# An attention and feed-forward layer on one core: the second query unit goes chunk by chunk, the first slots are reordered, and the last gate and the last stores are done another way

## Chip, core and metric

One Trainium2 chip, one core of it. The metric is the device time of one execution in microseconds (us). Engines are named as in the profile: PE (TensorE), DVE (VectorE), ACT (ScalarE), POOL (GpSimd) and SP (SyncE, which only issues DMAs here).

## The reference

```
q, k, v = x @ Wq.T, x @ Wk.T, x @ Wv.T         # x: 1024 x 256; 16 q heads, 4 k/v heads of 128
q = q*cos + rotate_half(q)*sin                 # k likewise
qf, kf = elu(q) + 1, elu(k) + 1                # elu(x)+1 = max(min(exp(x),1), x+1)
for s in 0..1023:                              # causal linear attention
    state += k_s v_s^T;  z += k_s
    out_s = (q_s state) / (q_s z + 1e-6)
x1 = layernorm(x + out @ Wo.T)
w1, w3, w2 = ternary(w1), ternary(w3), ternary(w2)      # -s, 0 or s, s = mean|w|
y  = layernorm(x1 + (silu(x1 @ w1.T) * (x1 @ w3.T)) @ w2.T)
```

Everything is float32 to the caller. Large products are done in fp32r with both operands split into a high part and a rest, so that one product is three passes (low*high, high*high, high*low).

## The kernel before, in words

The sequence is four pairs of 256 rows, a pair is two chunks of 128. A *unit* is what one weight piece gives for one pair: unit 0 of a pair is k for its four heads, units 1 to 4 are the four q groups of four heads; `unit(pair, r) = 5*pair + r`. A unit takes this way: PE projects it into PSUM (`project`, L405, 24 matmuls of 256 columns; in the first pair k and the first q by `project_raw`, L381, in plain fp32 from the unsplit weight, chunk by chunk); ACT copies its halves swapped into `by_sin` (`swap_halves`, L692); POOL multiplies that by sin (`times_sin`, L1379); DVE multiplies the projection by cos into `by_cos` (`times_cos`, L962, reads PSUM); DVE adds the two (`rotated`, L969, both inputs in SBUF); ACT takes exp (`exps`, L748); DVE makes the feature (`feature`, L980, both inputs in SBUF). PE may project the next unit only once `times_cos` of the one before has left the bank.

A *slot* n (0 to 31) is one q group on one chunk: `scores` (L477), DVE `mask` (L1047), `attend` (L496, L498, and L502, which makes the update of the state), DVE `normalise` (L1053 to L1063), `turn_attn` (L515, four transposes), the split of the turned result (`split_attn`: ACT L692, DVE L1069), and `out_project` two slots later (L530, 12 matmuls, with the split Wo). On PE a slot is: `scores(n)`, `items(n)` (the projections that this slot has room for), `out_project(n-2)`, transposes, `turn_attn(n-1)`, `attend(n)`. Each q chunk is split again for `scores`: `q_high` on ACT (L692), `q_low` on POOL (L1384; that of slot 0 on DVE, L1039).

Each weight piece is split once: ACT makes the high part (`split_weight`, L692), POOL (L1361) or DVE (L952) subtracts for the rest. `HIGH`, `BY_POOL` and `BY_DVE` say in which order. K, Q0 to Q3 and V are the projection pieces, 6 to 9 are the four parts of Wo. `SLOT` says in which raw buffer a piece lands; 7, 8 and 9 reuse the buffers of three q pieces, so SP loads them only when those are split. SP works through its loads in program order.

The order on each engine is written out by hand: `slot(n)` of every engine lists that engine's work in slot n, and a list of calls ahead of it does the start. In the first pair POOL's slot 0 is `q_low(1)`, `split_weight(Q3)`; slot 1 `q_low(2)`, `times_sin(3)`; slot 2 `q_low(3)`, `times_sin(4)`, `split_weight(7)`; slot 3 `q_low(4)`, `times_sin(5)`, `split_weight(8)`; slot 4 `q_low(5)`, `times_sin(6)`, `split_weight(9)`; slot 5 `q_low(6)`. DVE's slot is `split_attn(n-2)`, `normalise(n-1)`, `mask(n)`, and then unit work.

From slot 26 the feed-forward part starts: `hidden(i)` (L566, 8 matmuls), ACT `tanh` (L815), DVE `silu_part` (L1148) and `make_gate` (L1158), ACT `split_gate` (L692), POOL `gate_low` (L1405), `down(i)` (L584, four matmuls: two halves by high and low). At slot 28 the x1 of pair 2 is turned on PE (`turn_x1`, L540) into the bank of `turn_attn`, and both ACT and DVE read it from there (`split_x1`, L692 and L1098). After slot 31 the last pair does residual, statistics, `power` (POOL, L1394), `make_x1` (DVE, L1092), `turn_x1` and six more `hidden`/`down` pairs. The result leaves by `residual2` (L1174), `stats2` (L1183 to L1188), `power2` (POOL, L1400), `shifts` (L1194), `normalise` on ACT (L828) and, for the last chunk, on DVE (L1352); SP stores the chunks (L363, L365).

Of the kernel before, what the change touches and what calls it, by code (L numbers as in the profile page):

```python
# [44 lines left out]
def build(nc, x_seq, x_t, wq_t, wk_t, wv_t, wo_t, w1_t, w3_t, w2_t, tables, out):  # L45
    with ExitStack() as ctx:
# [323 lines left out]
        def _(pe):  # L370
            def project_raw(u):
                pe.wait_ge(s_xt[0], 16)
                if u:
# [215 lines left out]
            def items(n):  # L589
# [3 lines left out]
                if j == 0:  # L593
# [3 lines left out]
                    else:  # L597
                        turn_k(0, at_ps)
                        turn_k(1, ps[:, 7, :])
                        project(3, 0)  # L600
                        project(3, 1)
                elif j == 1 and pair:
                    project(unit(pair, 4), 0)
                    project(unit(pair, 4), 1)
# [895 lines left out]
```

## Time and profile before

| | us |
|---|---|
| median of 3 runs (280.97 to 283.45) | 280.99 |
| the profiled execution | 280.64 |
| its span in the profile | 278.8 |
| PE busy | 260.6 (93%) |
| DVE busy | 223.8 (80%) |
| ACT busy | 152.2 (55%) |
| POOL busy | 146.1 (52%) |

The profiled execution is 1.84 us longer than its span: what lies ahead of the first record and behind the last. Row times are microseconds from the start of the span. In a timeline row the columns are start, duration, engine, line, operation, what is written and read, shapes, and in brackets how long the engine sat idle before it and who released it.

### The profile page before, as it was taken

The numbers are of one execution on the slowest core, as the hardware profiler recorded it, in microseconds if no ns is written. First come the engines' busy times: TensorE is split into PE (matmuls) and PEld (weight loads), VectorE is DVE, ScalarE is ACT, GpSimd is POOL, SyncE is SP. The second block draws the span as 40 slices with busy tenths as digits, with TensorE's granted clock in tenths as the row PEclk, the third lists the DMA queues.
The fourth block names the chain that finished last, engine by engine and source line by source line (L and its number), as shares of the span: only waits on it lengthen the run. The fifth ranks groups of instructions, "written<-read, shape, count | busy, mean of one in ns | idle before, by whom it ended". The sixth has DMA issues, their size and how long they took to land.

```text
span 278.8 us, 5366 instructions
## 1 busy us (share of the span) xinstructions
PE 260.6 (93%) x2040; PEld 247.7 (89%) x2040; DVE 223.8 (80%) x405; ACT 152.2 (55%) x227; POOL 146.1 (52%) x99
## 2 busy tenths in 40 slices
PE   8988798989999999999999999999999899998990
PEld 8957587978999999999999999999999799997980
DVE  2877979699995879978959699899798678547893
ACT  4687864956473765574734554827334544432652
POOL 0798775994853525519425445395444334223561
PEclk9999999999999999999999999999999999999997
DMA  7962430107200010000000000000000000100012
GB/s 230 339 203 78 133 133 1 41 0 254 86 0 2 0 40 1 2 0 2 1 0 2 1 2 0 4 0 2 0 2 0 0 2 0 41 0 2 1 38 75
DMA packets 9032, 11.99 MB, mean 43 GB/s; under 512 B 518, under 2 KB 6448, under 8 KB 9008
## 3 DMA queue, kind: packets, MB, share of 16 engines
q1 hardware_dynamic: 9008, 11.67, 12.9%
q8 instruction: 16, 0.26, 0.4%
q14 instruction: 8, 0.07, 0.1%
HBM read 10.61 MB, written 1.05 MB: 42 GB/s over the span
## 4 chain that ended last, share of the span: by engine, by line
PE 66%; DVE 8%; POOL 4%; ACT 3%; issue 2%; POOLq 0%; DVEq 0%; ACTq 0%
PE ps L530 14%; PE ps L405 12%; PE ps L496 8%; PE ps L498 8%; PE ps L477 6%; PE ps L566 5%; PE ps L515 4%; PE ps L435 2%; PE ps L584 2%; PE ps L502 2%; POOL by_sin L1379 2%; DVE qf L980 1%; ACT x_all L828 1%; DVE kft L980 1%; POOL q_lo L1384 1%
## 5 line engine op out<-in xcount | busy, mean ns | idle before, releaser
L1384 POOL TENSOR_TENSOR q_lo<-qf,q_hi 128x512 fp32r<-128x512 f32 x31 | 46.9, 1511 | 37.0 <-ACT q_hi L692 37.0
L1379 POOL TENSOR_TENSOR by_sin<-by_sin,cos_sin 128x1024 f32<-128x1024 f32 x18 | 46.0, 2556 | 34.2 <-ACT by_sin L692 34.2
L692 ACT ACTIVATE by_sin<-ps 64x1024 f32<-64x1024 f32 (+1 forms) x40 | 39.1, 978 | 28.2 <-PE ps L405 27.8
L405 PE MATMUL ps<-xc_lo,w_hi 128*128 128x256 f32 x144 | 41.0, 285 | 3.9 <-DVE by_cos L962 1.5
L498 PE MATMUL ps<-state,qf 128*128 128x129 f32 x224 | 43.3, 275 | 0.0
L405 PE MATMUL ps<-xc_hi,w_hi 128*128 128x256 f32 x144 | 40.6, 282 | 0.0
L405 PE MATMUL ps<-xc_hi,w_lo 128*128 128x256 f32 x144 | 40.6, 282 | 0.0
L1405 POOL TENSOR_TENSOR w_hi<-by_cos,w_hi 114x256 fp32r<-114x256 f32 (+1 forms) x24 | 17.4, 738 | 38.8 <-ACT w_hi L692 38.5
L530 PE MATMUL ps<-wo_hi,at_lo 128*128 128x256 f32 x124 | 35.3, 285 | 0.4 <-DVE at_lo L1069 0.4
L962 DVE TENSOR_TENSOR by_cos<-ps,cos_sin 128x1024 f32<-128x1024 f32 x18 | 22.0, 1221 | 16.8 <-ACT by_sin L692 16.7
L530 PE MATMUL ps<-wo_lo,at_hi 128*128 128x256 f32 x124 | 34.8, 281 | 0.0
L530 PE MATMUL ps<-wo_hi,at_hi 128*128 128x256 f32 x124 | 34.7, 280 | 0.0
L498 PEld LDWEIGHTS ps<-state,qf 128*128 128x128 f32 x224 | 34.0, 192 | 0.0
L405 PEld LDWEIGHTS ps<-xc_lo,w_hi 128*128 128x128 f32 x144 | 27.4, 190 | 6.9 <-issue 5.9
L969 DVE SCALAR_TENSOR_TENSOR by_cos<-by_cos,by_sin 128x1024 f32<-128x1024 f32 x18 | 29.2, 1622 | 0.1
L405 PEld LDWEIGHTS ps<-xc_hi,w_hi 128*128 128x128 f32 x144 | 27.4, 191 | 0.9
L405 PEld LDWEIGHTS ps<-xc_hi,w_lo 128*128 128x128 f32 x144 | 27.5, 191 | 0.0
L692 ACT ACTIVATE at_hi<-ps 128x512 fp32r<-128x512 f32 x31 | 18.3, 592 | 15.9 <-PE ps L515 15.8
L1069 DVE TENSOR_TENSOR at_lo<-ps,at_hi 128x512 fp32r<-128x512 f32 x31 | 21.1, 682 | 7.2 <-ACT at_hi L692 7.2
L748 ACT ACTIVATE qf<-by_cos,neg_one 128x1024 f32<-128x1024 f32 x15 | 17.3, 1151 | 17.1 <-PE ps L502 11.3
L496 PE MATMUL ps<-raw,probs 128*128 128x129 f32 x128 | 24.8, 275 | 0.0
L530 PEld LDWEIGHTS ps<-wo_hi,at_lo 128*128 128x128 f32 x124 | 23.6, 191 | 1.0 <-DVE at_lo L1069 0.6
(133 smaller groups left out, 689.7 us busy)
## 6 DMA issues: line engine op xcount, KB each, us to landing
raw_ffn<-wo_t SPq DMA_DIRECT2D x4, 512.0 KB, 3.9
raw_ffn<-wq_t SPq DMA_DIRECT2D x3, 512.0 KB, 9.8
raw_ffn<-w_t SPq DMA_DIRECT2D x2, 682.0 KB, 4.8
xt<-x_t SPq DMA_DIRECT2D x4, 256.0 KB, 5.9
cos_sin<-tables SPq DMA_DIRECT2D x4, 256.0 KB, 4.1
x_all<-x_seq SPq DMA_DIRECT2D x1, 1024.0 KB, 6.4
out<-x_all SPq DMA_DIRECT2D x8, 128.0 KB, 1.7
raw_ffn<-w_t SPq DMA_DIRECT2D x1, 570.0 KB
```

The source lines that it names most:

```text
L405: last = nc.tensor.matmul(dst[:, h, :], wp[:, k, h * P:(h + 1) * P], xp[:, k, :], start=(k == 0 and m == 0), stop=(k == KT - 1 and m == 2))
L496: last = nc.tensor.matmul(o, probs[:, h * P:(h + 1) * P], values, start=True, stop=chunk == 0)
L498: last = nc.tensor.matmul(o, qf[(GROUPS * pair + g) % 2][:, h, c * P:(c + 1) * P], state[:, g, 0:VW], start=False, stop=True)
L530: last = nc.tensor.matmul(y_ps[:, c, :], ap[:, h * P:(h + 1) * P], wp[:, hh, :], start=(hh == 0 and m == 0 and c == 0), stop=(hh == HEADS ...
L692: return nc.scalar.activation(out_ap, in_ap, ACT.Copy)
L748: nc.scalar.activation(dst, by_cos[u % 2][:, :, :], ACT.Exp, bias=neg_one[:, :]).then_inc(a_ex, 1)
L962: nc.vector.tensor_tensor(by_cos[u % 2][:, :, :], unit_ps(u), table(pair, 0), ALU.mult).then_inc(v_cos, 1)
L969: nc.vector.scalar_tensor_tensor(by_cos[u % 2][:, :, :].rearrange(flat), by_cos[u % 2][:, :, :].rearrange(flat), 1.0, by_sin[u % 2][:, :, ...
L1069: nc.vector.tensor_tensor(lo, at_ps, hi.bitcast(F32), ALU.subtract).then_inc(v_al, 1)
L1379: nc.gpsimd.tensor_tensor(by_sin[u % 2][:, :, :], by_sin[u % 2][:, :, :], sin, ALU.mult).then_inc(g_sin, 1)
L1384: nc.gpsimd.tensor_tensor(q_lo[n % 2][:, :, :], qf[(GROUPS * pair + g) % 2][:, :, c * P:(c + 1) * P], q_hi[n % 2][:, :, :].bitcast(F32), A ...
L1405: nc.gpsimd.tensor_tensor(g_lo[i % HC][0:n, :], gate[i % 2][0:n, :], g_hi[i % HC][0:n, :].bitcast(F32), ALU.subtract).then_inc(f_gl, 1)
```

## The change

The diff, cut to its core.

```diff
 def chunk_ps(u, c):
-    return ps[:, 6 * u + c, :]...
+    return ps[:, (0, 6, 4)[u] + c, :]...
+def cos_part(u, c):
+    return chunk_ps(u, c) if u < 2 else by_cos[0][:, :, chunk_of(c)]
+def exp_part(u, c):
+    return chunk_ps(u, c) if u < 2 else qf[1][:, :, chunk_of(c)]
 def v_ps(chunk):
-    return score_ps if chunk == 1 else misc_ps
+    return ps[:, 0, :] if chunk == 1 else misc_ps
-SLOT = {K: 0, Q0: 1, V: 2, Q1: 3, Q2: 4, Q3: 5, 6: 6, 7: 3, 8: 4, 9: 5}
-HIGH = [K, Q0, Q1, Q2, Q3, 6, 7, 8, V, 9]
-BY_POOL = [K, Q0, Q1, Q2, Q3, 7, 8, 9]
-BY_DVE = [6, V]
+SLOT = {K: 0, Q0: 1, V: 2, Q2: 3, Q3: 4, Q1: 5, 6: 6, 7: 3, 8: 4, 9: 5}
+HIGH = [K, Q0, Q2, Q3, 6, 7, Q1, 8, V, 9]
+BY_POOL = [K, Q0, Q2, Q3, Q1, 8, 9]
+BY_DVE = [6, 7, V]
 # SP
-    wait_split(sp, [Q1, Q2, Q3][i - 7])
+    wait_split(sp, [Q2, Q3, Q1][i - 7])
-for row in range(CHUNKS - 1):          # stores by SP
+for row in range(CHUNKS - 2):
 # PE
     if u == 3:
         pe.wait_ge(v_qf, 1)
+        pe.wait_ge(a_v, 2)
 def project_v_raw(chunk):
+    if chunk == 1:
+        pe.wait_ge(v_qf0[0], 1)
 def scores(n):                          # n == 0
-        pe.wait_ge(a_v, 2)
 def down(i):
-    pe.wait_ge(f_gl, i + 1)
+    if i < LAST: pe.wait_ge(f_gl, i + 1)
+    else:        pe.wait_ge(f_g, LAST + 1)
+    if i == LAST:
+        for s in range(2):
+            last = nc.tensor.matmul(y2_ps[b][:, s, :], gate[i % 2][0:n, s * P:(s + 1) * P],
+                                    T2[0:n, j, :].bitcast(F32), ...)
 def items(n):
-    slot 0: turn_k(0), turn_k(1), project(3)    slot 2: project(4), project_v_raw(2)
+    slot 0: turn_k(0), turn_k(1)    slot 1: project_v_raw(2), project(3)    slot 2: project(4)
 def slot(n):
+    if n == 2: out_project(0)          # ahead of items(2)
     items(n)
...
-    if n:
+    if n and n != 28:
         turn_attn(n - 1)
     attend(n)
+    if n == 28:
+        turn_attn(n - 1)
 project_raw(1)
+project_raw(2)
 project_v_raw(0)
 project_v_raw(1)
-project(2, 0)
-project(2, 1)
 # ACT, start: after split Q0
-exps(0,0) split Q1 swap(1,0) k_high(0) exps(0,1) swap(1,1) exps(1,0) copy_v(0) q_high(0) split Q2
-copy_v(1) exps(1,1) swap_halves(2) k_high(1) q_high(1) copy_k(0) copy_k(1) split Q3 exps(2)
+exps(0,0) swap(1,0) k_high(0) exps(0,1) swap(1,1) exps(1,0) swap(2,0) q_high(0) swap(2,1) exps(1,1)
+copy_v(0) k_high(1) q_high(1) split Q2 copy_k(0) exps(2,0) exps(2,1) copy_v(1) copy_k(1)
 # ACT, slots
-slot 0: swap_halves(3)   1: q_high(2), split 6   2: ..., swap_halves(4), copy_v(2), split_x(1), split 7
-slot 3: ..., split 8, split V   4: ..., split 9
+slot 1: q_high(2), split Q3, split 6, swap_halves(3)   2: ..., split_x(1), swap_halves(4), copy_v(2), split 7
+slot 3: ..., split Q1, split 8   4: ..., split V   5: ..., split 9
 # ACT, end
-tanh(13), split_gate(12)
+split_gate(12), tanh(13)
-split_gate(23)
 normalise(3, 0)
+act.wait_ge(f_o, CHUNKS - 1)
+act.dma_start(out[S - 2 * P:S - P, :], x_all[:, CHUNKS - 2, :])
 # DVE, start
 first_feature(1, 0)
+first_times_cos(2, 0)
 first_q_low()
 first_rotated(1, 1)
+first_times_cos(2, 1)
 first_feature(1, 1)
-times_cos(2)
-first_k_low(1)
 # DVE, slots of the first pair, behind mask(n)
-0: rotated(2)   1: feature(2), times_cos(3), split 6   2: rotated(3), split_x(1), times_cos(4)
-3: feature(3), rotated(4), times_cos(5)   4: feature(4), rotated(5), times_cos(6)
+0: k_low(1), rotated(2,0), rotated(2,1), feature(2,0)   1: feature(2,1), split 6
+2: split_x(1), times_cos(3), rotated(3), times_cos(4)
+3: feature(3), rotated(4), split 7, times_cos(5)   4: feature(4), times_cos(6), rotated(5)
 # POOL, start and slots of the first pair
-K, Q0, times_sin(1,0), Q1, times_sin(1,1), Q2, times_sin(2)
+K, Q0, times_sin(1,0), times_sin(1,1), times_sin(2,0), times_sin(2,1)
-split Q3 in slot 0, 7 in slot 2, 8 in slot 3, 9 in slot 4
+split Q2 in slot 0, Q3 in slot 1 (ahead of times_sin(3)), Q1 in slot 3, 8 in slot 4, 9 in slot 5
-for i in range(17, 24): gate_low(i)
+for i in range(17, LAST): gate_low(i)
```

The rotation and the feature of unit 2 are now done by the chunk helpers (`first_times_cos`, `first_rotated`, `first_feature`), but unlike those of unit 1 they keep their product in `by_cos[0]` and their exp in `qf[1]`, both in SBUF, where unit 1 keeps them in PSUM.

## Rows read from the trace of the kernel before

**Rows 1.** Busy time of each engine in a stretch, with TensorE's clock, DMA share and GB/s
```profile
56.00:63.00 7.00, 5.71 (x47) 5.26 (x45) 6.96 (x9) 3.80 (x5) 7.00 (x4) 1.00 0.00 0
...
100.00:150.00 50.00, 50.00 (x402) 48.50 (x401) 40.72 (x78) 27.44 (x36) 25.14 (x14) 1.00 0.02 7
```

**Rows 2.** Timeline, PE: its wait ahead of `project(7)` in slot 5
```profile
59.45 0.36 PE L405 MATMUL ps<-xc_lo,w_hi 128*128 128x256 f32 x1 [1.29 <-DVE by_cos L962]
```

**Rows 3.** Timeline, DVE, 61 to 68 us
```profile
61.49 2.36 DVE L980 SCALAR_TENSOR_TENSOR kft<-kft,by_cos 128x1024 f32<-128x1024 f32 x1
63.77 2.29 DVE L969 SCALAR_TENSOR_TENSOR by_cos<-by_cos,by_sin 128x1024 f32<-128x1024 f32 x1
65.98 1.21 DVE L952 TENSOR_TENSOR w_lo<-raw,w_hi 128x1024 fp32r<-128x1024 f32 x1
```

**Rows 4.** Timeline, POOL, from 49 us
```profile
49.98 2.41 POOL L1379 TENSOR_TENSOR by_sin<-by_sin,cos_sin 128x1024 f32<-128x1024 f32 x1 [0.55 <-ACT by_sin L692]
...
60.36 2.40 POOL L1361 TENSOR_TENSOR wo_lo<-raw_ffn,wo_hi 128x1024 fp32r<-128x1024 f32 x1
62.72 2.26 POOL L1384 TENSOR_TENSOR q_lo<-qf,q_hi 128x512 fp32r<-128x512 f32 x1
```

**Rows 5.** Timeline, PE, the plain fp32 products of the start
```profile
5.48 7.64 PE L381 MATMUL ps<-xt,raw 128*128 128x128 f32 x64
...
12.96 3.60 PE L417 MATMUL ps<-raw,xt 128*128 128x512 f32 x8
```

**Rows 6.** Timeline, DVE, start, slots 0, 1 and 3
```profile
20.85 0.69 DVE L1025 SCALAR_TENSOR_TENSOR qf<-ps,by_cos 128x512 f32<-128x512 f32 x1 [0.76 <-ACT ps L726]
...
26.00 0.68 DVE L1047 TENSOR_TENSOR probs<-ps,const 128x512 f32<-128x512 f32 x1
...
28.68 0.69 DVE L1063 TENSOR_TENSOR attn<-ps,rden 128x512 f32<-128x512 f32 x1
...
31.58 1.23 DVE L962 TENSOR_TENSOR by_cos<-ps,cos_sin 128x1024 f32<-128x1024 f32 x1
...
43.68 0.68 DVE L1069 TENSOR_TENSOR at_lo<-ps,at_hi 128x512 fp32r<-128x512 f32 x1
```

**Rows 7.** Timeline, ACT, the swaps of units 4 and 5
```profile
37.56 2.05 ACT L692 ACTIVATE by_sin<-ps 64x1024 f32<-64x1024 f32 x2 [3.34 <-PE ps L405]
...
47.85 2.05 ACT L692 ACTIVATE by_sin<-ps 64x1024 f32<-64x1024 f32 x2
```

**Rows 8.** Timeline, PE in slot 28
```profile
223.35 0.63 PE L515 MATMUL ps<-const,attn 128*128 128x128 f32 x4 [1.50 <-DVE x1t_lo L1098]
```

**Rows 9.** Timeline, POOL, 255 to 258 us
```profile
255.10 0.73 POOL L1405 TENSOR_TENSOR w_hi<-by_cos,w_hi 114x256 fp32r<-114x256 f32 x1 [8.72 <-ACT w_hi L692]
255.78 0.69 POOL L1394 TENSOR_TENSOR rstd<-veps,neg_half 128x2 f32<-128x2 f32 x1
256.56 0.73 POOL L1405 TENSOR_TENSOR w_hi<-by_cos,w_hi 114x256 fp32r<-114x256 f32 x1
```

**Rows 10.** Timeline, DVE, 251 to 258 us
```profile
251.87 0.48 DVE L1158 SCALAR_TENSOR_TENSOR by_cos<-by_sin,scale,ps 114x256 f32<-114x256 f32 x1
...
255.03 0.17 DVE L1087 TENSOR_SCALAR veps<-mv 128x2 f32<-128x2 f32 x1
...
256.51 1.26 DVE L1092 TENSOR_SCALAR x_all<-raw,mv,rstd 128x256 f32<-128x256 f32 x2 [0.48 <-POOL rstd L1394]
```

**Rows 11.** Timeline, DVE, the end
```profile
271.29 0.37 DVE L1188 TENSOR_SCALAR veps_b<-mv_b 128x2 f32<-128x2 f32 x1
...
275.51 0.41 DVE L1352 TENSOR_SCALAR x_all<-by_cos,mv_b,rstd_b 128x256 f32<-128x256 f32 x1
```

**Rows 12.** Timeline, POOL, the end
```profile
270.05 1.60 POOL L1405 TENSOR_TENSOR w_hi<-by_cos,w_hi 114x256 fp32r<-114x256 f32 x2 [0.89 <-ACT w_hi L692]
```

**Rows 13.** Timeline, SP, the last store, and the stores' time from issue to landing
```profile
276.63 0.43 SPq L365 DMA_DIRECT2D out<-x_all  x1
...
DMA to landing us min/median/max: 1.7/1.7/2.9
```

More of the change, by code:

```diff
@@ L174, in build @@
         p_v = sem("v_projected")
-        p_u0 = [sem(f"first_chunk_projected{u}") for u in range(2)]
+        p_u0 = [sem(f"first_chunk_projected{u}") for u in range(3)]
         p_kn = sem("k_natural_ready")
@@ L189, in build @@
         a_ex = sem("exp_ready")
-        a_sh0 = sem("first_q_chunk_swapped")
-        a_ex0 = [sem(f"first_chunk_exp_ready{u}") for u in range(2)]
+        a_sh0 = [sem(f"first_chunk_swapped{u}") for u in range(3)]
+        a_ex0 = [sem(f"first_chunk_exp_ready{u}") for u in range(3)]
         a_kh0 = sem("first_k_chunk_high_split")
@@ L244, in build @@
         g_sin = sem("unit_times_sin")
-        g_sin0 = sem("first_q_chunk_times_sin")
+        g_sin0 = [sem(f"first_chunk_times_sin{u}") for u in range(3)]
         g_ql = sem("q_low_split")
@@ L580, in down @@
                     pe.wait_ge(f_r, b)
+                if i == LAST:
+                    for s in range(2):
+                        last = nc.tensor.matmul(y2_ps[b][:, s, :], gate[i % 2][0:n, s * P:(s + 1) * P],
+                                                T2[0:n, j, :].bitcast(F32), start=False, stop=True,
+                                                skip_group_check=True)
+                    last.then_inc(f_d, 1)
+                    return
                 for s in range(2):
@@ L599, in items @@
                         turn_k(1, ps[:, 7, :])
[L600 to L604, printed above, removed]
+                elif j == 1:
+                    if pair == 0:
+                        project_v_raw(2)
+                    u = unit(pair, 4) if pair else 3
+                    project(u, 0)
+                    project(u, 1)
                 elif j == 2 and more:
@@ L751, in q_high @@
                 pair, g, c = pgc(n)
-                if n == 0:
-                    act.wait_ge(v_qf0[1], 1)
+                if n in (0, 2):
+                    act.wait_ge(v_qf0[unit(pair, g + 1)], 1)
                 else:
@@ L849, in slot @@
                     q_high(n + 1)
-                if j == 0:
+                if j == 0 and pair:
                     swap_halves(unit(pair, 3))
@@ L853, in slot @@
                     copy_v(2 * pair + 1)
+                if n == 1:
+                    split_weight(Q3)
+                    split_weight(6)
+                    swap_halves(3)
+                if n == 2:
+                    split_x(1)
                 if (n == 2) if pair == 0 else (j == 1):
@@ L939, in _ @@
             normalise(3, 0)
+            act.wait_ge(f_o, CHUNKS - 1)
+            act.dma_start(out[S - 2 * P:S - P, :], x_all[:, CHUNKS - 2, :]).then_inc(s_out, 16)
         @block.vector
@@ L1210, in slot @@
                     else:
-                        rotated(2)
+                        first_k_low(1)
+                        first_rotated(2, 0)
+                        first_rotated(2, 1)
+                        first_feature(2, 0)
                 if j == 1:
                     if pair == 0:
-                        feature(2)
-                        times_cos(3)
+                        first_feature(2, 1)
                     else:
@@ L1230, in slot @@
                     else:
+                        split_x(1)
+                        times_cos(3)
                         rotated(3)
-                        split_x(1)
                         times_cos(4)
@@ L1246, in slot @@
                     feature(unit(pair, 4))
-                    if more:
+                    if more and pair:
                         rotated(nxt)
@@ L1250, in slot @@
                         times_cos(nxt + 1)
+                    if pair == 0:
+                        rotated(nxt)
                 if j == 5:
@@ L1448, in _ @@
             split_weight(Q0)
-            first_q_times_sin(0)
-            split_weight(Q1)
-            first_q_times_sin(1)
-            split_weight(Q2)
-            times_sin(2)
+            for u in (1, 2):
+                first_times_sin(u, 0)
+                first_times_sin(u, 1)
             for n in range(SLOTS):
@@ L1460, in _ @@
             power2(1)
-            for i in range(17, 24):
+            for i in range(17, LAST):
                 gate_low(i)
```

109 lines of the change are left out of this document (61 added, 48 removed).

## The prediction

> **What bounds the kernel now.** I read the table of stretches first. From 100 to 150 us PE is busy for all 50.00 us; before that it is not: 5.71 of 7.00 us in 56 to 63, where DVE has 6.96 and POOL 7.00 [rows 1]. So the kernel has a start of some 72 us in which PE waits, a long middle that PE alone sets, and an end. A microsecond won or lost by the time PE is full is a microsecond of the result; in the middle only a stall of PE counts. The waits of PE in the start are of about 1 us each, like the 1.29 us ahead of `project(7)` [rows 2]. The timelines of DVE and POOL, read side by side, show the rest.
>
> **What holds DVE and POOL in the start.** A DVE operation with both inputs in SBUF and 1024 columns takes 1.21 us when POOL is idle (the split of V at 65.98), but 2.36 and 2.29 us at 61.49 and 63.77 [rows 3]. POOL's split begun at 60.36 ends at 62.76, and the DVE operation ends 1.09 us behind that; POOL's `q_low` has waited since 62.72 and ends at 64.98, 1.13 us behind DVE's end at 63.85; the next DVE operation ends at 66.06, 1.08 behind POOL's [rows 3, 4]. They don't slow each other by a share, they take turns, and the one that waits gets the next turn. `times_cos` and `mask`, which read PSUM, keep 1.23 and 0.68 us [rows 6]. So there is one resource, I call it the port, used by `rotated`, `feature`, `k_low`, `split_x` and the weight splits on DVE (1.1 us of port for 1024 columns, about 0.55 for 512) and by all of POOL's passes (2.3 and 1.14 us). Between 49.98 and 67.2 it has no gap: on POOL `times_sin(5)`, split 8, `q_low(5)`, `times_sin(6)`, split 9, `q_low(6)`, which is 4 x 2.3 + 2 x 1.14 = 11.5 us, and on DVE `feature(4)`, `rotated(5)`, `feature(5)`, `rotated(6)`, split V, 5 x 1.13 = 5.7 us; together 17.2 us, the stretch itself.
>
> The Trainium skill (SBUF — State Buffer, "Who interferes with whom") says the same in stronger words: a DVE instruction with two SBUF inputs and a POOL instruction that reads SBUF exclude each other for the whole instruction, and the first to issue wins. The other reading of the long rows, a slowdown by a factor of 1.9 while both run, would make each collision below cost about 0.6 us for 512 columns in place of up to 2.3. It speaks against the change, since the second q unit is worked from SBUF, where the first one is read from PSUM. What hangs on it is the difference between the two cases of step B.
>
> **Part A, up to `mask(0)`.** `project(2)`, 24 passes of 0.12 us (2.9), and its wait for POOL's rest of Q1 go; `project_raw(2)` is half of the 64 records of 7.64 us less some start, 3.6 us, the two V chunks 3.4 [rows 5]. PE: 12.96 + 3.6 + 3.4 = 20.0 for `scores(0)`. DVE gets two cosine chunks (0.69 each) and had 0.76 us idle ahead of the row at 20.85 [rows 6], so `feature(1,1)` ends at 21.9 where it ended at 21.54. `mask(0)` then follows at once, at 21.9 instead of 26.0 [rows 6], since `times_cos(2)` and `k_low(1)` no longer stand ahead: 4.1 us won.
>
> **Part B, slots 0 and 1.** Behind `mask(0)` and ahead of `normalise(0)` DVE has four passes of the port, each 0.55 or a little more: `k_low(1)`, `rotated(2,0)`, `rotated(2,1)`, `feature(2,0)`. POOL has `q_low(1)` (1.14) and the split of Q2 (2.3) ready in the same time and takes a turn between them: 22.5 + 0.65 + 1.14 + 0.55 + 2.3 + 0.55 + 0.55 = 28.2; with 1.1 us of `normalise` the result is there at 29.3, where it was at 29.37 [rows 6]. The 4.1 us are gone. `exps(2,1)` waits for `rotated(2,1)` (27.65) on ACT, and behind it there stand `copy_v(1)` and `copy_k(1)`. `project(3)` now waits for `copy_v(1)` (bank 0): 29.0 to 31.9. Then on PE `turn_attn(0)`, `attend(1)` to 34.4, `scores(2)` to 35.1; on ACT the swap of unit 3 (2.05) to 34.15; on DVE split 6 behind POOL's split of Q3 to 35.1, `split_attn(0)`, `normalise(1)` and `mask(2)` to 37.4, `split_x(1)` to 37.9, and `times_cos(3)` to 39.1, where it was done at 32.8 [rows 6]. PE may start `project(4)` at 39.2, so the swap of unit 4 begins at 42.2 in place of 37.56 [rows 7]. Behind it stand only `copy_v(2)` and split 7 ahead of the high part of the turned slot 1, so DVE's `split_attn(1)` comes at 46.4 in place of 43.68 [rows 6], and the swap of unit 5 at 50.55 in place of 47.85 [rows 7]: **2.7 us late**. If POOL's split of Q2 doesn't get its turn between the two `rotated` chunks, everything from there is 1.3 us earlier: **1.4 us late**.
>
> **Part C, slots 3 to 6.** In the dense stretch the port gets split 7 on DVE (1.1 us, ahead of `times_cos(5)`) and, of POOL's splits, Q1, 8 and 9 instead of 8 and 9 (2.3 us): 3.4 us more. `times_cos(6)` now goes ahead of `rotated(5)` and must wait for its swap (about 0.7 us in which DVE does nothing, in place of the 1.29 us of PE in [rows 2]). Against it stand the gaps that DVE had ahead of the stretch, filled by a late start. Carried forward turn by turn, `rotated(5)` ends at 63.45 (before 58.17) and split V at 72.5 (before 67.2): 2.6 us on top. Bounds of this part: 0, if w9 slips behind everything that PE waits for and split 7 fills an idle DVE, and 3.4. PE's other additions are the 0.7 us of plain fp32 in part A, which is hidden, since PE waits later; that cover gone, it costs 0.7. DMA: piece 9 can load only when Q1 is split (about 58), x and the feed-forward weights behind it; all are needed from 65 and 93 us on, at no cost.
>
> Start: 2.7 + 2.6 = 5.3, or 1.4 + 2.6 = 4.0. I take 4.5, nearer the second, since several of the turns hang on leads under 0.3 us; bounds -1.5 (the 4.1 us of part A reach PE in part) and +7.
>
> **Part D, slot 28.** PE sat idle for 1.50 us until `x1t_lo` had been read from the bank [rows 8]. `attend(28)`, over 2 us of work, needs nothing of it and now fills the gap: **-1.5**. `mask(29)` stays where it was but is wanted later than it comes.
>
> **Part E, after slot 31.** `gate(12)` was ready at 252.35, the statistics at 255.20 [rows 10], but POOL did `gate_low(12)` from 255.10 and `power` only from 255.78, and then `gate_low(13)` from 256.56, which held the second half of `make_x1` to 257.77 [rows 9, 10]. With the high part of gate 12 made ahead of `tanh(13)`, `power` runs from 255.25, `make_x1` follows `gates(13)` at 256.0 and ends at 256.8 ahead of `gate_low(13)`. PE has `down(12)` and `hidden(15)` done by then. Gain 0.5 to 1.0; I take **-0.9**.
>
> **Part F, the last gate and stores.** `down(23)` no longer waits for POOL, whose last two rests ended at 271.65 [rows 12]; two plain fp32 products of 256 columns are about 0.85 us in place of 0.5. But `power2(2)` waits for the variance at 271.66 anyhow [rows 11], and `residual2(3)` stands behind it on DVE. **0** (bounds -0.1 and +0.4). The last store of SP was issued at 276.63, behind that of chunk 6, though its data was ready at 275.92 [rows 11, 13]; now chunk 6 leaves by ACT at about 276.3 and chunk 7 by SP at 276.0: **-0.35**. A first DMA of ACT is not in this trace; by the stores it takes 1.7 to 2.9 us to land [rows 13], so -0.4 to +0.9. The Trainium skill (DMA: Bandwidth & Descriptors, "Issuing engines are not separate DMA queues") says that a second issuing engine saves the issue time alone; by that 0.43 us would be the most, about what is taken.
>
> **Sum.** 4.5 - 1.5 - 0.9 - 0.35 = +1.75 us. The profiled execution took 280.64, its span 278.8: 280.64 + 1.75 = 282.4; the median of the runs is 0.35 above it, so 282.7 against 280.99, or +0.6%. A change of about 1% (2.8 us) is what a measurement of this kernel can tell from none.
>
> **Rivals.**
> 1. *The early slot pays* (0.27). The ports' turns fall well: POOL's split of Q2 comes behind the chunks of unit 2, `copy_v(1)` isn't late, and PE's waits of the start shrink. For it: the 4.1 us at `mask(0)`, and PE's waits of the start to win from [rows 1, 2]. Against: `project(3)` and `project(4)` both come later, and they set the swaps. Start -1.5, end -2.75: 276.7.
> 2. *Neutral start* (0.2): part B costs 1, part C nothing, since DVE had gaps. +1 - 2.75: 279.2.
> 3. *Slower* (0.23). The port is the bound to the full, and two more turns are lost, for example split 6 behind Q3 and `rotated(6)` behind 9, each 2.3 or 1.1: start 5.3 + 2.3 = 7.6, less 2.75: 285.8. It decides from a start of over 5.6 us lost on.
> 4. *The chunks don't do what they say*: the turns on the port make unit 2 ready no earlier than before, which is rival 3 in its result.
>
> The forecast itself has 0.3, with its own range 281 to 284.5. Of it all but a small part is within 1%. Together: faster 0.27, same 0.47, slower 0.26. The range that leaves two in ten out is 276.8 to 286.2.
>
> **What would show it.** `mask(0)` at about 22; a first `rotated` or `feature` chunk of unit 2 of over 2 us; `project(4)` at 37.5 to 39.5; the swap of unit 5 at 49 to 50.6; DVE and POOL in turn without a gap from 51 to 71; PE full only from about 76.5; no wait of PE in slot 28; `make_x1` done 0.5 to 1 us sooner behind the residual; the last two stores issued within 0.4 us of each other. The forecast is wrong if `project(4)` starts before 36 or PE is full before 72.

## The result, and the profile after

After: 286.87 us (median of four runs, 285.88 to 287.56), before: 281.01 on the same chip; ratio 1.0195 [1.0155, 1.0235]. The forecast was 282.7, its range ended at 286.2: the change is slower by 2% (1.6 to 2.4), outside the range. The profiled execution took 286.24, its span 284.2 in place of 278.8.

The table of stretches of the kernel after (stretch, its length, busy time of PE, of PE's weight loads, of DVE, ACT and POOL, granted TensorE clock as a share of full speed, DMA share, GB/s):

```profile
21.00:28.00 7.00, 4.85 (x25) 3.26 (x25) 6.94 (x8) 4.39 (x8) 4.13 (x3) 1.00 0.00 1
28.00:35.00 7.00, 5.96 (x38) 5.99 (x39) 5.52 (x8) 4.84 (x8) 4.04 (x2) 0.76 0.24 76
35.00:42.00 7.00, 4.08 (x30) 3.44 (x30) 5.54 (x9) 2.37 (x4) 3.64 (x2) 1.00 0.23 77
...
56.00:63.00 7.00, 6.17 (x52) 6.16 (x53) 5.29 (x9) 5.94 (x7) 7.00 (x5) 1.00 0.25 68
...
70.00:77.00 7.00, 4.39 (x34) 4.00 (x33) 6.96 (x9) 4.66 (x5) 6.17 (x4) 1.00 0.28 92
...
100.00:150.00 50.00, 50.00 (x402) 48.45 (x401) 43.45 (x80) 29.91 (x42) 26.50 (x15) 1.00 0.02 7
```

The middle is full as before [rows 1]. PE is busy for 4.08 of 7 us from 35 to 42 and for 4.39 from 70 to 77; before, the same stretches had 7.00 and 6.76. From 28 to 35 the granted clock is 0.76, where before it was 1.00.

The timeline of PE of the kernel after, the first product behind each wait that matters (start, duration, engine, line, operation; in brackets the wait and what ended it):

```profile
29.04 0.36 PE L414 MATMUL ps<-xc_lo,w_hi 128*128 128x256 f32 x1 [1.97 <-ACT v L716]
...
41.35 0.36 PE L414 MATMUL ps<-xc_lo,w_hi 128*128 128x256 f32 x1 [2.58 <-issue]
...
48.01 0.35 PE L414 MATMUL ps<-xc_lo,w_hi 128*128 128x256 f32 x1 [1.31 <-issue]
...
75.36 0.39 PE L539 MATMUL ps<-wo_hi,at_lo 128*128 128x256 f32 x1 [2.60 <-DVE at_lo L1105]
...
80.92 0.36 PE L414 MATMUL ps<-xc_lo,w_hi 128*128 128x256 f32 x1 [1.21 <-DVE by_cos L994]
```

These are `project(3)`, `project(4)`, `project(5)`, `out_project(4)` and `project(8)`. Where `issue` stands, the profile names nobody that PE waited for; `project(4)` starts 0.22 us behind the end of `times_cos(3)` (39.92 + 1.21), which must have left the bank. The last starts at 80.92; in the trace of before it starts at 72.44. **The start costs 8.5 us.** The waits of PE from 13 to 82 us add up to 13.8 us (ten of them, 0.31 to 2.61), before to 7.46: 6.3 us more. The plain fp32 products of part A are 0.7 us more of work. The rest is work that takes longer at a lower clock. Windows of 1 us of the kernel after (last but two: granted clock):

```profile
29.00:30.00 1.00, 0.96 (x8) 0.99 (x9) 1.00 (x3) 1.00 (x3) 0.27 (x1) 0.96 0.81 284
30.00:31.00 1.00, 1.00 (x6) 1.00 (x6) 0.28 (x1) 1.00 (x2) 1.00 (x1) 0.50 0.00 1
...
33.00:34.00 1.00, 1.00 (x9) 1.00 (x9) 1.00 (x1) 0.31 (x1) 0.76 (x1) 0.83 0.00 0
```

PE had waited for 1.97 us, worked for one, and then got 0.50, the lower of its two levels (1.2 GHz), until about 33.3: `project(3)` took 4.6 us instead of 24 x 0.12 = 2.9. 6.3 + 0.7 + some 1.6 make the 8.5; PE's busy time over the whole span, which holds the last two, grew from 260.6 to 262.6 us.

The timeline of DVE of the kernel after:

```profile
21.67 0.68 DVE L1083 TENSOR_TENSOR probs<-ps,const 128x512 f32<-128x512 f32 x1
...
22.87 4.53 DVE L1050 SCALAR_TENSOR_TENSOR by_cos<-by_cos,by_sin 128x512 f32<-128x512 f32 x2
...
28.39 0.69 DVE L1099 TENSOR_TENSOR attn<-ps,rden 128x512 f32<-128x512 f32 x1
...
31.57 3.27 DVE L984 TENSOR_TENSOR wo_lo<-raw_ffn,wo_hi 128x1024 fp32r<-128x1024 f32 x1 [1.29 <-ACT wo_hi L716]
36.39 0.69 DVE L1105 TENSOR_TENSOR at_lo<-ps,at_hi 128x512 fp32r<-128x512 f32 x1 [1.55 <-ACT at_hi L716]
...
39.92 1.21 DVE L994 TENSOR_TENSOR by_cos<-ps,cos_sin 128x1024 f32<-128x1024 f32 x1
...
71.29 3.41 DVE L984 TENSOR_TENSOR w_lo<-raw,w_hi 128x1024 fp32r<-128x1024 f32 x1
74.62 0.68 DVE L1105 TENSOR_TENSOR at_lo<-ps,at_hi 128x512 fp32r<-128x512 f32 x1
```

`mask(0)` is done 4.3 us earlier than before [rows 6], and `normalise(0)` at 29.08, where it was at 29.37. What lies between is two `rotated` chunks of 4.53 us together. POOL in the same stretches:

```profile
24.04 2.81 POOL L1404 TENSOR_TENSOR w_lo<-raw_ffn,w_hi 128x1024 fp32r<-128x1024 f32 x1
...
31.39 2.37 POOL L1404 TENSOR_TENSOR w_lo<-raw_ffn,w_hi 128x1024 fp32r<-128x1024 f32 x1
...
64.63 3.37 POOL L1404 TENSOR_TENSOR wo_lo<-raw_ffn,wo_hi 128x1024 fp32r<-128x1024 f32 x1
...
70.25 3.36 POOL L1404 TENSOR_TENSOR wo_lo<-raw_ffn,wo_hi 128x1024 fp32r<-128x1024 f32 x1
```

They are the splits of Q2, Q3, 8 and 9. The first, the second and the fourth stand beside a long row of DVE, which ends 1.1 us behind POOL's end (0.55 us in the first case, a chunk of 512 columns): turns, as in [rows 3, 4]. The split of 8 is itself the one that waited, 3.37 us where that of Q3 took 2.37. The split of V took 3.41 us behind 9, where it took 1.21 before, and `split_attn(4)` and with it `out_project(4)` stood behind it. The Trainium skill (SBUF — State Buffer, "Who interferes with whom") gives the exclusive lock for this pair of engines, and the trace agrees, with 3.41 us against 1.21 for the same operation.

ACT of the kernel after: what `project(3)` waited for, and the swaps of units 4 and 5 [rows 7]:

```profile
27.44 0.72 ACT L752 ACTIVATE qf<-by_cos,neg_one 128x512 f32<-128x512 f32 x1 [2.05 <-DVE by_cos L1050]
28.06 0.58 ACT L716 ACTIVATE v<-ps 128x512 f32<-128x512 f32 x1
...
44.49 2.05 ACT L716 ACTIVATE by_sin<-ps 64x1024 f32<-64x1024 f32 x2 [7.09 <-PE ps L414]
...
52.82 2.05 ACT L716 ACTIVATE by_sin<-ps 64x1024 f32<-64x1024 f32 x2
```

The swaps are 6.9 and 5.0 us late. The end, timeline of the kernel after (all engines):

```profile
232.19 0.60 PE L524 MATMUL ps<-const,attn 128*128 128x128 f32 x4
...
262.10 0.69 POOL L1437 TENSOR_TENSOR rstd<-veps,neg_half 128x2 f32<-128x2 f32 x1 [1.66 <-DVE veps L1123]
...
262.82 0.74 DVE L1128 TENSOR_SCALAR x_all<-raw,mv,rstd 128x256 f32<-128x256 f32 x2
...
277.21 1.03 PE L596 MATMUL ps<-w_lo,by_cos 112*128 112x256 f32 x4
...
278.06 0.16 DVE L1230 SCALAR_TENSOR_TENSOR shift<-mv_b,rstd_b 128x2 f32<-128x2 f32 x1 [0.80 <-POOL rstd_b L1443]
278.28 0.88 DVE L1210 SCALAR_TENSOR_TENSOR by_cos<-ps,scale,x_all 128x256 f32<-128x256 f32 x2
...
281.68 0.33 SPq L373 DMA_DIRECT2D out<-x_all  x1
281.99 0.37 ACTq L971 DMA_DIRECT2D out<-x_all  x1
```

`turn_attn(27)` follows `attend(28)` without a wait, in place of the 1.50 us of [rows 8]. `residual(3)` stands 6.83 us behind its old place, so some 1.65 of the 8.5 are back by then; `make_x1` ends at 263.56, 5.79 behind, another 1.04; the end of the span is 5.4 behind, another 0.34 (at the last `shift` it is 5.7). The end gains 3.1 us.

### The profile page after: what moved, and what is told of

Read it like the earlier page. It is cut to its first block, busy times and chain, and to the rows that moved or that the text cites. A ratio compares the mean times of both kernels' runs of the same rounds, so it can differ in the third digit from the quotient of the medians.

```text
span 284.2 us, 5389 instructions
## 1 busy us (share of the span) xinstructions
PE 262.6 (92%) x2048; PEld 249.9 (88%) x2048; DVE 227.0 (80%) x409; ACT 152.2 (54%) x229; POOL 143.6 (51%) x98
## 3 DMA queue, kind: packets, MB, share of 16 engines
HBM read 10.61 MB, written 1.05 MB: 41 GB/s over the span
## 4 chain that ended last, share of the span: by engine, by line
PE 74%; DVE 14%; issue 5%; ACT 5%; POOL 1%; POOLq 0%; DVEq 0%; ACTq 0%
PE ps L414 17%; PE ps L539 14%; PE ps L505 8%; PE ps L507 8%; PE ps L486 6%; PE ps L575 5%; PE ps L524 4%; PE ps L446 2%; DVE by_cos L1050 2%; PE ps L604 2%; ACT by_sin L716 2%; PE ps L511 2%; DVE by_cos L1001 2%; PE ps L684 2%; DVE w_lo L984 1%
## 5 line engine op out<-in xcount | busy, mean ns | idle before, releaser
L1422 POOL TENSOR_TENSOR by_sin<-by_sin,cos_sin 128x1024 f32<-128x1024 f32 x17 | 41.9, 2462 | 39.4 <-ACT by_sin L716 39.4
L414 PE MATMUL ps<-xc_lo,w_hi 128*128 128x256 f32 x136 | 39.5, 291 | 8.2 <-issue 5.0
L414 PE MATMUL ps<-xc_hi,w_hi 128*128 128x256 f32 x136 | 39.1, 288 | 0.0
L414 PE MATMUL ps<-xc_hi,w_lo 128*128 128x256 f32 x136 | 39.1, 287 | 0.0
L539 PE MATMUL ps<-wo_hi,at_lo 128*128 128x256 f32 x124 | 35.1, 283 | 4.2 <-DVE at_lo L1105 4.2
L414 PEld LDWEIGHTS ps<-xc_lo,w_hi 128*128 128x128 f32 x136 | 26.6, 195 | 11.6 <-issue 10.7
L994 DVE TENSOR_TENSOR by_cos<-ps,cos_sin 128x1024 f32<-128x1024 f32 x17 | 20.8, 1221 | 19.9 <-ACT by_sin L716 19.9
L1448 POOL TENSOR_TENSOR w_hi<-by_cos,w_hi 114x256 fp32r<-114x256 f32 (+1 forms) x23 | 16.7, 739 | 34.2 <-ACT w_hi L716 34.1
L414 PEld LDWEIGHTS ps<-xc_hi,w_lo 128*128 128x128 f32 x136 | 26.7, 196 | 0.0
L1001 DVE SCALAR_TENSOR_TENSOR by_cos<-by_cos,by_sin 128x1024 f32<-128x1024 f32 x17 | 25.6, 1508 | 0.0
L774 ACT ACTIVATE qf<-by_cos,neg_one 128x1024 f32<-128x1024 f32 x14 | 16.1, 1151 | 14.7 <-PE ps L511 11.3
```

The costliest lines, as they stand in the source:

```text
L414: last = nc.tensor.matmul(dst[:, h, :], wp[:, k, h * P:(h + 1) * P], xp[:, k, :], start=(k == 0 and m == 0), stop=(k == KT - 1 and m == 2))
L539: last = nc.tensor.matmul(y_ps[:, c, :], ap[:, h * P:(h + 1) * P], wp[:, hh, :], start=(hh == 0 and m == 0 and c == 0), stop=(hh == HEADS ...
L994: nc.vector.tensor_tensor(by_cos[u % 2][:, :, :], unit_ps(u), table(pair, 0), ALU.mult).then_inc(v_cos, 1)
L1001: nc.vector.scalar_tensor_tensor(by_cos[u % 2][:, :, :].rearrange(flat), by_cos[u % 2][:, :, :].rearrange(flat), 1.0, by_sin[u % 2][:, :, ...
L1422: nc.gpsimd.tensor_tensor(by_sin[u % 2][:, :, :], by_sin[u % 2][:, :, :], sin, ALU.mult).then_inc(g_sin, 1)
L1448: nc.gpsimd.tensor_tensor(g_lo[i % HC][0:n, :], gate[i % 2][0:n, :], g_hi[i % HC][0:n, :].bitcast(F32), ALU.subtract).then_inc(f_gl, 1)
```

## The experiments

Times are medians, ratios are to before. "Start" is the beginning of `project(8)` in the profiled run less its 72.44 of before.

**The end alone**, and slot 28 alone. Before, plus parts D, E and F; then before, plus part D:

```diff
-                if n:
+                if n and n != 28:
                     turn_attn(n - 1)
...
+                if n == 28:
+                    turn_attn(n - 1)
```

> The kernel before with only the edits of the end: turn_attn(27) behind attend(28), split_gate(12) ahead of tanh(13), the unsplit last gate, and the store of chunk 6 from ACT. Theory (the end gains what the two traces show there, the start alone loses): the wait of 1.50 us ahead of turn_attn(27) is gone, make_x1 ends 1.0 us sooner behind the residual, the last store 0.35 sooner; together -2.7 to -3.1, so 278.0 to 278.3, 0.990 of before. Rival (the end gains only because the longer start changed how engines meet there, or the first store of ACT has a price of its own): less than 1.5 us, over 279.5.

> The kernel before with only turn_attn(27) behind attend(28). Theory: PE's wait of 1.50 us goes and nothing is late instead, 1.5 to 1.7 us faster than before. Rival (the gap moves to the next slot): less than 1 us.

Measured: 277.49 us, 0.9879 [0.9863, 0.9896], that is -3.25 us and faster than both kernels; slot 28 alone 278.77, 0.9922 [0.9893, 0.9951], -2.3. So the end is worth somewhat more than the 2.75 us that its steps said. The interval of slot 28 alone reaches from 1.4 to 3.0 us; in its profiled run `residual(3)` starts at 251.05, 2.24 us sooner than before, but 0.57 of that is there already at `scores(28)`, ahead of the edit (215.66 for 216.23), so that the edit itself gives 1.67. The start then costs 5.9 + 3.25 = 9.1 us by the medians (8.5 in the profiled runs).

**Idle products against the clock.** After, plus nine products of 128 columns into an unread part of a bank ahead of `project(3)`; then twelve more ahead of `project(4)`. They compute nothing that is used.

```diff
+                    if pair == 0:
+                        pe.wait_ge(v_qf, 1)
+                        for _ in range(9):
+                            nc.tensor.matmul(ps[:, 1, 0:P], ones[:, :], ones[:, :], start=True, stop=True)
```

> The changed kernel with nine idle products of 128 columns (2 us) into a free bank ahead of project(3), where PE waits 1.97 us and then runs 3.4 us at the lower clock. Theory A (the clock fell because PE was idle, and its 1.5 us sit on the path): project(3) takes 3.1 us instead of 4.6, the time falls by 1 to 1.6 us, to 285.3 to 285.9. Rival B (DVE's split of 6, blocked on the port until 34.8, is as late as project(3), so the clock costs nothing): project(3) is short, but split_attn(0) starts at 34.8 or later and the time falls by less than 0.5 us. Rival C: the clock falls in spite of the filler.

> The changed kernel with idle products ahead of project(3) (nine) and ahead of project(4) (twelve, into the bank of the turned slot 0, already read), the two longest waits of PE in its start. Theory A (the lower clock that follows a long wait costs 1.5 us or more and is the spread between the runs, 283.9 at a mean clock of 0.991 and 285.6 at 0.984): no stretch of the start below 0.99, project(3) and project(4) 3.1 us each, every run near 284.3. Rival (the clock falls anyway, or its loss is hidden by DVE's wait for the port): 286 or more.

Measured: 286.2, 1.0181 [1.0145, 1.0217], and 284.62, 1.0134 [1.0112, 1.0156]. Windows of the first, then of the second:

```profile
30.00:32.00 2.00, 2.00 (x19) 2.00 (x18) 0.71 (x2) 1.65 (x2) 2.00 (x2) 1.00 0.03 8
...
38.00:40.00 2.00, 0.00 (x0) 0.00 (x0) 2.00 (x2) 0.00 (x0) 0.43 (x1) 1.00 0.01 4
40.00:42.00 2.00, 1.67 (x8) 1.70 (x9) 1.35 (x2) 0.00 (x0) 0.00 (x0) 0.61 0.00 0
```

```profile
40.00:44.00 4.00, 3.82 (x33) 3.85 (x33) 1.23 (x1) 0.69 (x1) 0.00 (x0) 1.00 0.00 0
72.00:74.00 2.00, 0.00 (x0) 0.00 (x0) 2.00 (x2) 1.96 (x4) 1.52 (x2) 1.00 0.19 33
74.00:76.00 2.00, 1.82 (x8) 1.82 (x9) 1.97 (x7) 0.92 (x1) 1.67 (x2) 0.55 0.87 311
```

With one wait filled, `project(3)` ran at 1.00, and the clock fell behind the next wait, ahead of `project(4)`; with both filled it fell behind the third, ahead of `out_project(4)`. In these two profiles filling only moved the low stretch to the next long wait. One run of the first had a mean clock of 0.997, a span of 282.5 and 284.34 us; the others (0.985 to 0.991) had spans of 284.2 to 285.0. The clock is worth about 2 us.

**`copy_v(1)` ahead of `exps`**, which removes what `project(3)` waited for; and the same with POOL's split of Q2 held until both `rotated` chunks are done (`pool.wait_ge(v_ro, 3)`), or with Q3 held behind split 6 (`pool.wait_ge(v_w, 1)`):

> The changed kernel with copy_v(1) on ACT right behind copy_v(0), ahead of the exps of unit 2. Theory A (part B of the prediction: project(3) waits for copy_v(1), which stands behind exps(2,1), which waits for the port): project(3) starts at 27.5 instead of 29.04 and at the full clock, swap(3) 3 us sooner; the rest of the chain is then held by DVE's split 6 (34.8), so split_attn(0) is 1.5 us sooner and the time falls by 1.5 to 2.5, to 284.4 to 285.4. Rival (the rest of the start is bound by the port alone): less than 0.7 us.

> The changed kernel with copy_v(1) early (as in the earlier run) and POOL's split of Q2 held back until both rotated chunks of unit 2 are done, so that it takes no turn between them. Theory A (that turn of 2.3 us is part of the loss): rotated(2,1) ends at 25.5 instead of 27.2, mask(1) at 27 instead of 29.1, project(3) at 28, and the time falls by 0.7 to 1.5 us against the 285.2 of copy_v(1) early alone. Rival (project(3) waits for the split of Q2 itself, and split 6 for that of Q3, so what DVE wins is waited off again): within 0.5 us of 285.2.

> The changed kernel with copy_v(1) early and with POOL's split of Q3 held until DVE has split piece 6. Theory A (with project(3) early, DVE's split 6, 3.3 us with its wait for the port, is what makes split_attn(0) late): split 6 takes 1.2 us, times_cos(3) starts at 35.9 instead of 37.3, project(4) and all behind it 1.3 us sooner, 283.6 to 284.3 against 285.2 of copy_v(1) early alone. Rival (the swap of unit 3 and the high part of slot 0 on ACT are as late): within 0.5 us of 285.2.

Measured: 285.2, 1.0158 [1.0143, 1.0174]; 285.19, 1.0146 [1.0118, 1.0174]; 285.64, 1.0164 [1.0131, 1.0197]. The first wins 1.7 us, with a new wait of 1.81 us ahead of `out_project(0)`, and behind that wait the clock was at 0.50 for 6.8 us, from about 36 to 42.8. Holding a split wins nothing in the time. (The profiled runs of both holds had the lower clock twice, in 40 to 44 and in 74 to 78 us, so what a hold would be worth at the same clock isn't shown.) DVE with Q2 held:

```profile
23.44 2.38 DVE L1050 SCALAR_TENSOR_TENSOR by_cos<-by_cos,by_sin 128x512 f32<-128x512 f32 x2
26.00 2.79 DVE L1061 SCALAR_TENSOR_TENSOR qf<-qf,by_cos 128x512 f32<-128x512 f32 x1 [0.19 <-ACT qf L752]
```

The two chunks take 2.38 us instead of 4.53, and the `feature` chunk behind them takes the turn that they were spared. With Q3 held, split 6 took 1.23 instead of 3.27, but `at_lo(0)` still waited for ACT until 34.31, and the wait ahead of `project(4)` was 2.82.

**Where the splits of part C stand.** Before, with `times_cos(6)` ahead of `rotated(5)`; before, with split 7 on DVE; after, with split 7 back on POOL:

> The kernel before with only times_cos(6) ahead of rotated(5) on DVE in slot 4. Theory A (part C: DVE waits for the swap and rotated(5) then misses its turn on the port, ending 1.5 us later): 0.4 to 1.5 us slower than before. Rival (PE's wait of 1.29 us ahead of project(7) was the loss, and its end is a gain): 0.3 us or more faster.

> The kernel before with only the split of piece 7 on DVE in slot 3, behind rotated(4), instead of on POOL in slot 2. Theory A (one more pass on the port in the dense stretch): times_cos(5) at 50.5 instead of 49.9, 0.3 to 0.9 us slower. Rival (it fills DVE's idle 1.64 us there): within 0.2 us of before.

> The changed kernel with the split of piece 7 on POOL in slot 2 again, where POOL idles 7.2 us, instead of on DVE in slot 3. Theory A (the dense stretch on the port sets the loss of slots 3 to 6): 1.1 us of DVE and up to 1.1 of waiting go out of the stretch, times_cos(5) starts at 54.9 instead of 55.4 and the time falls by 0.5 to 1.5, to 285.4 to 286.4. Rival (times_cos(5) waits for its swap until 54.9 anyway, and the stretch has room): less than 0.4 us.

Measured: 280.85, 1.0004 [0.9991, 1.0016]; 280.9, 1.0007 [0.9995, 1.0018]; 286.99, 1.0219 [1.018, 1.0258]. None of it moves the time, though in the first `rotated(5)` ended 2.5 us later than before (60.68 for 58.17). Split 7 took the same 2.30 us on DVE in the kernel before as in that after, at no cost.

Then split 9: in POOL's slot 6, ahead of `q_low(8)`; the same with `copy_v(1)` early and Q3 held; and in slot 7, behind `q_low(8)`.

```diff
-                if n in (4, 5):
-                    split_weight(n + 4)
+                if n == 4:
+                    split_weight(8)
...
+                if n == 7:
+                    split_weight(9)
```

> The changed kernel with POOL's split of piece 9 in slot 6 behind k_low(1) instead of in slot 5. Theory A (in slot 5 it takes a turn of the port between rotated(6) and DVE's split of V, which takes 3.41 us instead of 1.21, and PE then waits 2.61 us for split_attn(4)): the split of V takes 1.2 us, PE's wait ahead of out_project(4) is about 0.5 us, and the time falls by 1.8 to 2.6 us, to 284.3 to 285.1. Rival (the next turn, k_low(1) or q_low(7) against feature(6), takes it back, or PE's loss is set by the swaps): less than 0.8 us.

> The three together: copy_v(1) early, Q3 held behind split 6, 9 in slot 6. Theory A (the loss is the sum of single waits, each on the path, and the lower clock follows the long ones): 285.2 less 1.3 less 2.2 less up to 1.5 for the clock, 280.2 to 281.7; the start then loses 3 to 4 us on that of before, and the end gives back 3.2. Rival (they hide one another): over 283.

> The changed kernel with POOL's split of 9 in slot 7 behind q_low(8). Theory A (its turn in slot 5 cost 2.2 us of the result; in slot 6 it stood ahead of q_low(8), which PE needed): V's split takes 1.2 us, no new wait ahead of scores(8), 1.8 to 2.6 us less than the changed kernel where the clock is the same: 284.3 to 285.1. Rival (what slot 5 gives, another slot takes again): within 0.8 us of 286.9.

Measured: 288.47, 1.0237 [1.0184, 1.0291]; 285.62, 1.0161 [1.0133, 1.0189]; **283.59, 1.0093 [1.0061, 1.0125]**. POOL and PE with 9 in slot 6:

```profile
82.52 3.35 POOL L1404 TENSOR_TENSOR wo_lo<-raw_ffn,wo_hi 128x1024 fp32r<-128x1024 f32 x1
85.83 2.97 POOL L1427 TENSOR_TENSOR q_lo<-qf,q_hi 128x512 fp32r<-128x512 f32 x2
...
87.65 0.47 PE L486 MATMUL ps<-q_hi,kt_lo 128*128 128x512 f32 x1 [2.44 <-ACT q_hi L716]
```

and DVE and POOL with 9 in slot 7:

```profile
71.95 1.21 DVE L984 TENSOR_TENSOR w_lo<-raw,w_hi 128x1024 fp32r<-128x1024 f32 x1
...
83.94 2.85 POOL L1404 TENSOR_TENSOR wo_lo<-raw_ffn,wo_hi 128x1024 fp32r<-128x1024 f32 x1
```

In both the split of V is at 1.21 us again and the wait of 2.60 ahead of `out_project(4)` is 0.41. In slot 6 the turn is only moved: `q_low(8)` stands behind it, and PE waits 2.44 us at `scores(8)`. (The row names ACT's `q_hi`; that was long done, POOL's `q_lo` was late.) That kernel is no faster than the one after; in its profiled run the clock was also lower a third time, from about 89 to 92.4 us, behind that wait. The second, three edits together, had been expected at 280.2 to 281.7 and took 285.62: the wait at `scores(8)` is in it too, 2.43 us. In slot 7 nothing that is due stands behind the split, and 3.3 us are won.

**The moves of slots 0 and 1 alone.** Before, with `project(3)`, the swap of unit 3 and `times_cos(3)` where the change puts them, and unit 2 made as before:

```diff
-                        project(3, 0)
-                        project(3, 1)
...
+                elif j == 1:
+                    if pair == 0:
+                        project_v_raw(2)
+                    u = unit(pair, 4) if pair else 3
```

> The kernel before with only the slot moves: project(3) in slot 1 behind the third V chunk, the swap of unit 3 behind the split of 6 on ACT, times_cos(3) at the head of DVE's unit work in slot 2. Unit 2, the chunks, the order of the pieces and the end are as before. Theory M (the move is the loss: project(4) then has to wait for times_cos(3), which follows mask(2)): project(4) at 37 to 39 instead of 34.5, PE full 3 to 5 us later, 284 to 286. Rival P (the port's turns in slots 0 and 1, which this kernel doesn't have, are the loss): within 1.5 us of before.

Measured: 290.35, 1.0339 [1.0304, 1.0375], **+9.4 us**, with nothing else of the change in it, and far over the 284 to 286 expected. The timeline of PE there:

```profile
26.63 0.58 PE L496 MATMUL ps<-v,probs 128*128 128x129 f32 x1 [3.91 <-DVE probs L1048]
...
41.95 0.55 PE L405 MATMUL ps<-xc_lo,w_hi 128*128 128x256 f32 x1 [3.31 <-issue]
...
52.80 0.35 PE L405 MATMUL ps<-xc_lo,w_hi 128*128 128x256 f32 x1 [2.77 <-issue]
```

`project(3)` had filled the time in which PE waits for `mask(0)`; that wait is 3.9 us now and was 1.1. (The kernel after, whose mask is early, does not have this wait.) `project(4)` starts at 41.95, in the kernel after at 41.35, in that before at 34.49. Its windows of 2 us show the clock falling while PE still waits:

```profile
24.00:26.00 2.00, 0.00 (x0) 0.00 (x0) 2.00 (x3) 2.00 (x4) 2.00 (x2) 0.61 0.49 173
26.00:28.00 2.00, 1.37 (x6) 1.38 (x7) 2.00 (x2) 0.08 (x1) 2.00 (x2) 0.50 0.00 0
```

It was 0.50 from there to about 31.3 and again from 42 to 44.9. The waits of PE add up to 13.4 us, 5.9 over before; the other 2.9 of its 8.8 us of start are longer work, as its busy time shows (263.2 us over the whole span for 260.6).

**The parts together.** After, with `copy_v(1)` early, 9 in slot 7, and nine idle products ahead of `project(4)`:

> The changed kernel with copy_v(1) early, 9 in slot 7, and nine idle products ahead of project(4) against the lower clock. Theory A: 1.7 (as copy_v(1) early alone won) and 2.2 less, clock at 1.00 in the start: 281.5 to 283, so that the start still loses 4 to 5 us on that of before, which is then the slot moves and the port in slots 0 to 3. Rival (the three hide one another): over 284.

Measured: 281.62, 1.0023 [1.001, 1.0037]. No window of its start had a clock below 0.99 in the profiled run, and the waits of PE add up to 8.0 us (the idle products count as work). Start by kernel: with the moves alone 81.28 - 72.44 = 8.8, after 8.5, with 9 in slot 7 6.0, with all three 3.3. With the 3.2 of the end the last is even. The profiled run was the fastest of ten (280.73); six of them had a mean clock of 0.985 or 0.986 and took 281.5 to 282.2, so the lower clock is not gone from all of its runs.

The swap of unit 5 on ACT (before: 47.85) with the moves alone, with 9 in slot 7, and with all three:

```profile
56.69 2.05 ACT L692 ACTIVATE by_sin<-ps 64x1024 f32<-64x1024 f32 x2
53.48 2.05 ACT L716 ACTIVATE by_sin<-ps 64x1024 f32<-64x1024 f32 x2
50.82 2.05 ACT L718 ACTIVATE by_sin<-ps 64x1024 f32<-64x1024 f32 x2
```

With all three it is 2.97 us late, in the kernel after 4.97, with 9 in slot 7 5.63; what the start loses behind the swap is 0.34, 3.5 and 0.34. So of the 5.2 us that were repaired, 9's place gave 3.2, and `copy_v(1)` and the filled wait gave 2.0; how these divide wasn't measured.

## Why the prediction was wrong

**The term "start" failed**: 4.5 taken, 8.5 measured. The steps in it were part B, which let `project(3)` run at the full clock behind its wait, and part C, which put the loss to the number of turns and not to the one turn that PE waited for. The sum was +1.75 us, within what counts as no change; the medians are 5.9 apart.

*What bounds the kernel* held: the time lost in the start is the result's, the middle stayed full, and the turns on the port are in each of the places shown.

*Part A* was right: `mask(0)` at 21.67 for 21.9, and the 4.1 us gone again at `normalise(0)`, 29.08 for 29.3. The 0.7 us of plain fp32 was hidden there as said: PE still waited 1.05 us for DVE at 21.90.

*Part B* failed in size. The pass by hand had `project(4)` at 39.2 and the swap of unit 5 2.7 us late; they came at 41.35 and 4.97 us late. The pass had `project(3)` done at 31.9; with the lower clock it was done at 33.65, and what hangs on it came 1.4 to 1.7 us later, the swap of unit 3 at 33.69 for 32.1, `mask(2)` done at 38.76 for 37.4. `split_x(1)` then took 1.32 us with its turn on the port, where the pass had 0.5. The pass had PE wait for `copy_v(1)` until 29.0, and nowhere asked what clock it would get behind that. Of the two cases of B the first came true, and I had leaned toward the second, 1.3 us better.

*Part C* failed in its reason, and less in its size: 8.5 - 5.0 = 3.5 us were lost behind the swap of unit 5, for 2.6, just over the bound of 3.4. Carried forward turn by turn it had been right up to the split of V, which ended 7.5 us late (74.70 for 67.19), the 5.0 and 2.5 more; the last 1.0 is the wait of 1.21 us ahead of `project(8)`, where it was 0.24. I had put it to the sum of the turns, split 7 and the order at `rotated(5)` among them. Alone these two cost nothing. What costs is one turn, that of split 9 ahead of the split of V, with `split_attn(4)` behind it: 3.41 us against 1.21, and a wait of PE of 2.60. With 9 in slot 7 the 3.5 us are 0.34. A port that is fully used is not the bound at each place; what stands behind the turn decides.

*The value taken* failed as a step of its own: the working gave 5.3 or 4.0, and 4.5 was chosen because "several of the turns hang on leads under 0.3 us". The leads fell on the bad side, and the bound of +7 was too low by the clock. 5.3 would have given 283.5, also too low.

*Part D*: 1.5 forecast, about 1.65 in the trace. Alone it gave 2.3 us by the medians and 1.67 in the trace, so the trace bears out the removed wait and the rest is spread between runs. *Part E*: 0.9, and 1.04. *Part F*: 0 and -0.35. The unsplit gate cost some 0.1 us: its products end at 278.24, and `residual2(3)` starts 0.22 us behind the start of `shift`, where it was 0.08. The stores gave 0.34. The first store of ACT landed after 1.8 us, SP's after 1.7, so the saving was that of issue time alone. The Trainium skill (DMA: Bandwidth & Descriptors, "Issuing engines are not separate DMA queues") says so, and the trace agrees, with 0.34 us won, and an issue of 0.33 us on SP at 281.68 followed at once by one of 0.37 us on ACT at 281.99.

*Rivals.* The third was nearest (285.8, start 7.6), but in part by luck. Split 6 behind Q3 (3.27 us) stood in part B already (until 35.1, measured 34.84), and with Q3 held its turn was worth nothing; the late turn at 9 is in the trace, though before V and not before `rotated(6)`. It had nothing of the clock. That "`project(3)` and `project(4)` both come later, and they set the swaps" stood only as an argument against rival 1. By the run with the moves alone they cost 8.8 us of start by themselves, all of it up to the swap of unit 5 (56.69, 8.84 late). In the kernel after, that swap is 4.97 late: the rest of the change at the start, with the early mask, takes 3.9 us of it back, and the 3.5 behind the swap are lost again. How much of the 4.97 is the moves' in the kernel after isn't shown by this, since the moves alone meet a late mask.

What stays open: how much of the waits themselves, in the kernel with the moves alone and in that after, comes from projections that ran at the lower clock; why of several runs of one kernel some show a mean clock of 0.984 and some of 0.991; and whether the chunks pay if `project(3)` stays in slot 0, which wasn't tried.

## What to carry to other kernels

Where a projection fills the wait for a mask, bringing the mask forward wins less than moving the projection away costs (3.9 us for 8.8 here): follow the late chain (projection, swap, cosine, next projection), not the result that becomes early. Place a large pass on a shared port by what is queued behind it and behind the operation that it delays: one slot later won nothing, one more 3.3 us. Try independent edits apart: here the end alone gives 277.49 us, and the change as a whole hides it.

## What the runs showed of the hardware

The granted TensorE clock fell to 0.50 (1.2 GHz) at single waits of 1.8 to 3.9 us in an otherwise busy start: about 1 us after work had begun again behind 1.97 us, and already within the wait of 3.9. It stayed low for some 3.3 to 6.8 us. Not each such wait did it: `project(4)` ran at 1.00 behind 2.58 us in the kernel after, and at 0.50 behind 2.96 us in that with 9 in slot 7, whose `project(3)` kept 1.00 behind the same 1.97 us. Where a wait that leads to a fall is filled, the fall can come behind the next.

At the last gate two plain fp32 products of 256 columns (four records) took 1.03 us, 277.21 to 278.24, where I had taken 0.85.
